# Stores of split activations issued by GpSimd instead of SyncE, one sample's exponentials on ScalarE, one sample loaded earlier

## Chip, cores and metric

One core of a Trainium2 chip runs the kernel. The metric is the device time of one execution in microseconds (us), median of the runs shown.

## The reference

The input is 16 samples of 256 tokens with 256 channels. Each sample goes through a bottleneck adapter (256 to 128, relu, 128 to 256, weights by the sample's profile number) with its residual and a layer norm, then through a mixture of experts in which every token is cut into 8 heads of 32 channels, and each head chooses 2 of 16 experts:

```python
z = jax.nn.relu(jnp.einsum('bsh,bhk->bsk', hidden, Wd) + bd)
y = hidden + jnp.einsum('bsk,bkh->bsh', z, Wu) + bu
...
t = (x @ Wm + bm).reshape(bs * L_ * H, HD)
w = jax.nn.softmax(t @ expert_emb, axis=-1)
topw, topi = jax.lax.top_k(w, K)
hmid = jax.nn.gelu(jnp.einsum('td,edi->tei', t, W1) + b1, approximate=False)
eo = jnp.einsum('tei,eio->teo', hmid, W2) + b2
comb = (jnp.take_along_axis(eo, topi[:, :, None], axis=1) * topw[:, :, None]).sum(axis=1)
return x + comb.reshape(bs, L_, d) @ Wo + bo
```

All of it is in float32.

## The kernel before, in words

**Tiling.** The kernel computes all 16 experts for every head and weights the results with a routing that is zero for 14 of them. A sample `s` has two halves `c` of four heads each; a half is a tile of 1024 columns (4 heads of 256 tokens). Its 16 experts come in four groups `g` of four. So a sample is 8 blocks, and block `k = 8 * s + 4 * c + g` is: four hidden multiplications (`hidden`, line 973, 128 x 1024 into a pair of PSUM banks each), four gelus on ScalarE (line 562), the expert multiplications (line 982) into one pair of banks, the weighting on VectorE with the bias and the routing `wb` (line 763, into `wout`), and the sum over experts on GpSimd (lines 470 and 475, into `total`, and 481 into `mixT`). There are 128 blocks.

**Preparation beside it.** Between the blocks TensorE does the small stages of later samples, by the list in `stage`: in the 8 blocks of pair `p` come `turn`, `heads0`, `heads1` and `logits` of sample p + 2, then `project0` of sample p - 1, `down` and `up` of sample p + 3, and `project1`. For the first pair the list is `FIRST_PAIR`. `turn` transposes the normalised rows `yn`; `scale_ynT` (VectorE, line 636) scales them into `ynT`. `rectify` is the relu after `down`. GpSimd adds the input and the upper bias into `xb` (line 437), which VectorE adds after `up` (line 604); GpSimd computes the inverse deviation (lines 442, 445), and VectorE normalises with it (line 623).

**Parts.** The hidden multiplication takes each activation as a high part (`hi`, ScalarE, line 536) and a low part (`lo`, GpSimd, line 457), stacked in 128 rows. The parts go to a scratch in DRAM (`store_parts`: two stores for `hi`, line 314, two for `lo`, line 317, 128 KB each) and come back stacked into `parts` (`load_parts`, line 336).

**Routing.** `choose` is a list of 19 steps on VectorE that finds the two best experts and their weights. `FIRST_STEPS` and `STEPS` say which steps stand in which block. For samples after the first the exponential is taken from a half-angle tangent (`half_angle` on ScalarE, line 556, five steps of VectorE: 5, 8, 12, 13 and 14); for sample 0 ScalarE computes it itself (line 550), between two loads of its function table (lines 572, 574). The finished `route` is transposed on TensorE (`turn_route`, line 924), copied on VectorE (`keep_route`, line 741), stored (`store_route`, line 340) and loaded, repeated over 32 rows a head, into `wb` (`load_wb`, line 360, four loads of 512 KB; for the first halves `load_wb_split`, line 350).

**What sets the order.** Each engine has its own program, written out by hand, and waits on semaphores. SyncE issues nearly all transfers in one queue, in program order: a wait there holds all that stands behind it. PSUM is four pairs of banks. `ring_order` gives every use its pair in the order of TensorE's program by `RING`; a use waits until what last lay in its pair has been drained: a hidden result by its gelu, an expert result by its weighting, a small stage by the engine that reads it. The transposed routing lies in the second bank of the pair of the small stage ahead of it.

```python
            load_wb_split(0, 1)
            store_parts(1)
            load_profile(4)
            load_parts(1, 0)
            store_route(1)
            load_wb_split(1, 0)
            store_parts(2)
            for p in range(1, SAMPLES):
...
                load_parts(p, 1)
                load_wb(p, 1)
                if real(p + 4):
                    load_sample(p + 4)
                if real(p + 2):
                    store_parts(p + 2)
```

Of the kernel before, what the change touches and what calls it, by code (L numbers as in the profile page):

```python
# [16 lines left out]
CC = D // P  # L17
# [22 lines left out]
FIRST_STEPS = {1: (0, 4), 2: (4, 8), 3: (8, 12), 4: (12, 16)}  # L40
# [34 lines left out]
def steps_done(s, step):  # L75

    first = CHOOSE - len(EXP_SKIPS)
    if s == 0:
        return step + 1 - len([n for n in EXP_SKIPS if n <= step])
    return first + CHOOSE * (s - 1) + step + 1  # L80
# [10 lines left out]
def turned_in(k):  # L91

    if k == 6:
        return 1
    s = k // BLOCKS + 1
    return s if k % BLOCKS == 5 and s > 1 and real(s) else None
# [57 lines left out]
def build(nc, x, xt, ids, prof, wm, bm, emb, w1, b1, w2, b2, wo, bo, ident, rank, out):  # L154
    with ExitStack() as ctx:
# [76 lines left out]
        route_stored, out_stored = sem("route_stored"), sem("out_stored")  # L232
        parts_loaded = [sem(f"parts_loaded{i}") for i in range(CC)]
# [53 lines left out]
        def _(sp):  # L287
# [23 lines left out]
            def store_parts(s):  # L311
                sp.wait_ge(hi_ready, s)
                for c in range(CC):
                    sp.dma_start(parts_d[s, c, 0].rearrange("d a t -> a d t"), hi[s % 2][:, c].bitcast(F32)).then_inc(parts_stored[s % 2][c], 16)  # L314
                for c in range(CC):
                    sp.wait_ge(lo_ready, 2 * s + c + 1)
                    sp.dma_start(parts_d[s, c, 1].rearrange("d a t -> a d t"), lo[s % 2][:, c].bitcast(F32)).then_inc(parts_stored[s % 2][c], 16)  # L317

# [6 lines left out]
            def store_first_parts():  # L325
                sp.wait_ge(first_hi_ready, 2)
                sp.dma_start(parts_d[0, 1, 0].rearrange("d a t -> a d t"), hi[0][:, 1].bitcast(F32)).then_inc(parts_stored[0][1], 16)
                sp.wait_ge(lo_ready, 2)
                sp.dma_start(parts_d[0, 1, 1].rearrange("d a t -> a d t"), lo[0][:, 1].bitcast(F32)).then_inc(parts_stored[0][1], 16)
# [95 lines left out]
        def _(pool):  # L425
# [21 lines left out]
            def low_parts(s):  # L447
                for c in range(CC):
# [4 lines left out]
                    if s == 2 and c == 0:  # L453
                        pool.wait_ge(parts_placed[0], PLACES)
                    else:
                        at_least(pool, parts_stored[s % 2][c], 32 * (s // 2 - (s % 2 == 0 and c == 0)))
                    nc.gpsimd.tensor_tensor(lo[s % 2][:, c], hT[s % 2][:, c], hi[s % 2][:, c].bitcast(F32), ALU.subtract).then_inc(lo_ready, 1)  # L457

# [31 lines left out]
            low_parts(1)  # L490
            for p in range(SAMPLES + 1):
                for g in range(BLOCKS):
# [20 lines left out]
        def _(act):  # L513
# [14 lines left out]
            def high_parts(s):  # L528
                act.wait_ge(small_drained[where[("heads0", s)]], drained[("heads0", s)])
                act.wait_ge(small_drained[where[("heads1", s)]], drained[("heads1", s)])  # L530
                for c in range(CC):
                    if s == 2 and c == 0:
                        act.wait_ge(parts_placed[0], PLACES)
                    else:
                        at_least(act, parts_stored[s % 2][c], 32 * (s // 2 - (s % 2 == 0 and c == 0)))
# [12 lines left out]
            def exponentials_0():  # L548
                wait_ldiff(act, 0)
                nc.scalar.activation(prob[:], ldiff[0][:], ACT.Exp).then_inc(tanh_ready, 1)  # L550
# [21 lines left out]
            nc.scalar.preload_act_table_set("exp_and_others")  # L572
            exponentials_0()
# [517 lines left out]
```

## Time and profile before

| | |
|---|---|
| runs (us) | 655.67, 655.54, 654.77 |
| median | 655.54 |
| profiled execution, its own time | 651.83 |
| its span, first to last instruction | 650.0 |
| mean granted clock of TensorE | 0.995 |

The profiled execution is one execution by itself; its span is what the trace shows, and the other 1.8 us lie outside of it. In the trace PE is TensorE's multiplications, PEld its weight loads, DVE VectorE, ACT ScalarE, POOL GpSimd, and SPq the queue of transfers that SyncE issues. A row of the timeline gives the start, the length, the engine, the line, what is written from what, and how many instructions were merged; in square brackets stands the idle time ahead of it and what ended that. The opening is what lies before some 125 us; behind it the samples follow each other alike, 8 blocks in about 38.5 us, until the last two.

### The profile page before, as it was taken

To read this page: it belongs to the slowest core of one execution; us is meant where nothing else is said; L and a number is where in the kernel's file an instruction comes from. 1 tells how busy PE (TensorE), PEld (TensorE's weight loads), DVE (VectorE), ACT (ScalarE), POOL (GpSimd) and SP (SyncE) were. 2 spreads that over 40 slices of the span, in tenths; PEclk is the share of its full clock that TensorE was granted. 3 is DMA by queue.
4 is the path that set the end of the run, shared out by engine and by line. 5 is a ranking of instruction groups with operands and counts; after the bars stand their busy time and mean duration, and the time that the engine had idled before them with its cause. 6 is when DMAs were issued, how large, how long until landed. Compare 5 with 4: busy or idle time off the path is not lost.

```text
span 650.0 us, 15018 instructions
## 1 busy us (share of the span) xinstructions
PE 635.3 (98%) x5774; PEld 404.6 (62%) x5774; DVE 534.0 (82%) x1071; ACT 554.6 (85%) x565; POOL 400.2 (62%) x389
## 2 busy tenths in 40 slices
PE   6989998999999999999999999999999999999998
PEld 4656565566666666666666666666666666655665
DVE  2789886888889898898988889898898989978444
ACT  2578886898898889889889898888988888999994
POOL 2246674566757566675766766666675666566673
PEclk9999998999999999999999999999999999999999
DMA  8687696969779594976949598694968759394940
GB/s 231 187 210 186 169 212 163 222 186 220 184 168 219 141 223 135 225 199 145 236 136 223 145 212 212 137 223 137 227 172 186 161 140 211 91 227 106 226 84 33
DMA packets 40465, 116.22 MB, mean 179 GB/s; under 512 B 6090, under 2 KB 27210, under 8 KB 36170
## 3 DMA queue, kind: packets, MB, share of 16 engines
q1 hardware_dynamic: 40010, 115.00, 74.4%
q8 instruction: 46, 0.75, 0.5%
q10 hardware_dynamic: 384, 0.26, 0.2%
q14 instruction: 25, 0.20, 0.1%
HBM read 100.30 MB, written 14.42 MB: 176 GB/s over the span
## 4 chain that ended last, share of the span: by engine, by line
PE 85%; DMA 4%; ACT 4%; DVE 3%; SPq 3%; issue 1%; ACTq 1%; DVEq 0%
PE psum L973 34%; PE psum L982 33%; PE psum L901 5%; PE psum L933 5%; ACT hid L562 2%; PE psum L870 2%; PE psum L915 2%; PE psum L879 2%; DMA wb<-route_scratch 2%; DVE wout L763 1%; PE psum L892 1%; SPq L317 1%; SPq L314 1%; DMA route_scratch<-routeT 1%; DMA hid<-in_w 1%
## 5 line engine op out<-in xcount | busy, mean ns | idle before, releaser
L562 ACT ACTIVATE hid<-psum,b_s 128x1024 f32<-128x1024 f32 x512 | 530.9, 1120 | 64.3 <-PE psum L973 64.3
L475 POOL TENSOR_TENSOR total<-total,wout 128x512 f32<-128x512 f32 x190 | 247.6, 1303 | 146.1 <-DVE wout L763 132.4
L973 PE MATMUL psum<-parts,w_s 128*128 128x512 f32 x1024 | 287.2, 418 | 5.9 <-DVE wout L763 2.2
L763 DVE SCALAR_TENSOR_TENSOR wout<-psum,b_s,wb 128x256 f32<-128x256 f32 x512 | 220.7, 478 | 73.4 <-PE psum L982 69.2
L982 PE MATMUL psum<-hid,w_s 128*32 128x256 f32 x4096 | 248.9, 384 | 0.3 <-ACT hid L562 0.3
L973 PEld LDWEIGHTS psum<-parts,w_s 128*128 128x128 f32 x1024 | 182.8, 188 | 62.8 <-ACT hid L562 19.1
L982 PEld LDWEIGHTS psum<-hid,w_s 128*32 128x32 f32 x4096 | 120.8, 110 | 114.2 <-ACT hid L562 45.5
L470 POOL TENSOR_TENSOR total<-wout 128x512 f32<-128x512 f32 x32 | 41.2, 1287 | 45.3 <-DVE wout L763 45.3
L457 POOL TENSOR_TENSOR lo<-hT,hi 128x256 fp32r<-128x256 f32 x32 | 23.1, 743 | 32.3 <-ACT hi L536 22.7
L901 PE MATMUL psum<-ynT,wm_s 128*128 128x256 f32 x128 | 36.7, 412 | 0.5 <-ACT ynT L525 0.5
L933 PE MATMUL psum<-wo_s,mixT 128*128 128x256 f32 x120 | 33.9, 405 | 0.0
L901 PEld LDWEIGHTS psum<-ynT,wm_s 128*128 128x128 f32 x128 | 22.7, 195 | 14.9 <-issue 6.2
L481 POOL TENSOR_TENSOR mixT<-total 128x256 f32<-128x256 f32 x32 | 28.0, 875 | 2.5
L933 PEld LDWEIGHTS psum<-wo_s,mixT 128*128 128x128 f32 x120 | 20.3, 189 | 13.9 <-issue 11.5
L437 POOL TENSOR_TENSOR xb<-xin,pf 128x256 f32<-128x256 f32 x32 | 22.8, 731 | 9.5 <-DMA xin<-in_x 9.5
L695 DVE RECIPROCAL e_den<-e_den 128x256 f32<-128x256 f32 x15 | 26.1, 1738 | 0.0
L623 DVE TENSOR_SCALAR yn<-y,mv,rstd 128x256 f32<-128x256 f32 x32 | 23.1, 762 | 2.1 <-POOL rstd L445 2.1
L463 POOL TENSOR_TENSOR xin<-xin,bo_s 128x256 f32<-128x256 f32 x32 | 22.8, 735 | 0.0
L704 DVE TENSOR_TENSOR t_two<-t_one,t_two 128x256 f32<-128x256 f32 x16 | 20.8, 1298 | 0.5
L713 DVE TENSOR_TENSOR prob<-e_q 128x256 f32<-128x256 f32 x15 | 20.4, 1360 | 0.5
L604 DVE TENSOR_TENSOR y<-psum,xb 128x512 f32<-128x512 f32 x16 | 11.0, 691 | 11.5 <-PE psum L879 11.2
L644 DVE TENSOR_SCALAR hT<-psum,bm_s 128x256 f32<-128x256 f32 x32 | 15.3, 478 | 5.9 <-PE psum L901 5.9
(64 smaller groups left out, 412.0 us busy)
## 6 DMA issues: line engine op xcount, KB each, us to landing
wb<-route_scratch SPq DMA_DIRECT2D x116, 512.0 KB, 8.8
parts<-parts_scratch SPq DMA_DIRECT2D x62, 256.0 KB, 6.3
xT<-in_xt SPq DMA_DIRECT2D x16, 256.0 KB, 12.7
pf<-in_prof SPq DMA_DIRECT2D x16, 256.0 KB, 11.4
xin<-in_x SPq DMA_DIRECT2D x16, 256.0 KB, 12.8
parts_scratch<-hi SPq DMA_DIRECT2D x31, 128.0 KB
parts_scratch<-lo SPq DMA_DIRECT2D x31, 128.0 KB
out_rows<-fin SPq DMA_DIRECT2D x15, 256.0 KB, 5.2
```

The costliest lines, as they stand in the source:

```text
L457: nc.gpsimd.tensor_tensor(lo[s % 2][:, c], hT[s % 2][:, c], hi[s % 2][:, c].bitcast(F32), ALU.subtract).then_inc(lo_ready, 1)
L470: nc.gpsimd.tensor_tensor(total[:], wout[:, 0, 0:HALF], wout[:, 0, HALF:COLS], ALU.add).then_inc(summed, 1)
L475: nc.gpsimd.tensor_tensor(total[:], total[:], wout[:, g, h * HALF:(h + 1) * HALF], ALU.add).then_inc(summed, 1)
L481: nc.gpsimd.tensor_tensor(mixT[s % 2][:, c], total[:, 0:TOK], total[:, TOK:HALF], ALU.add).then_inc(summed, 1)
L562: nc.scalar.activation(hid[k % 2][:, j], hidden_banks(n), ACT.Gelu, bias=b1_s[:, e:e + 1]).then_inc(gelu_done, 1)
L623: nc.vector.tensor_scalar(yn[:, t], y[:, t], mv[:, t, 0:1], rstd[:, t:t + 1], ALU.subtract, ALU.mult).then_inc(yn_ready, 1)
L695: last = v.reciprocal(e_den[:], e_den[:])
L763: last = nc.vector.scalar_tensor_tensor(out=wout[:, g, at:at + TOK], in0=expert_bank(k, h)[:, j * TOK:(j + 1) * TOK], scalar=b2_s[:, e:e + 1],
L901: last = nc.tensor.matmul(small_bank(f"heads{o}", s)[:, 0:TOK], wm_s[:, c, o * P:(o + 1) * P], ynT[:, c], start=(c == 0), stop=(c == CC - 1))
L933: last = nc.tensor.matmul(small_bank(f"project{t}", s)[:, 0:D], mixT[s % 2][:, c, t * P:(t + 1) * P], wo_s[:, c], start=(c == 0), stop=(c ...
L973: last = nc.tensor.matmul(hidden_banks(n)[:, cols], w1_s[:, e], parts[c][:, cols], start=True, stop=True)
L982: last = nc.tensor.matmul(expert_bank(k, h)[HD * a:HD * (a + 1), j * TOK:(j + 1) * TOK], w2_s[:, GE * (k % GROUPS) + 2 * h + j], hid[k % 2 ...
```

## The change

The stores of the parts of samples 1 to 15 move from SyncE to GpSimd, right behind the low parts. The stores of sample 0's second half stay on SyncE and get a semaphore of their own. SyncE loads sample 5 behind profile 4 instead of behind the second half of sample 1. The exponentials of sample 1 are computed by ScalarE as those of sample 0 were, behind the last gelu of block 3; `choose` leaves out its five steps for it, and `FIRST_STEPS` is cut anew. The transposes of sample 2 are scaled by ScalarE, behind the high parts of sample 1. The transposed routing of sample 1 comes in block 5 (behind `logits`) instead of block 6 (behind `up`).

```diff
-FIRST_STEPS = {1: (0, 4), 2: (4, 8), 3: (8, 12), 4: (12, 16)}
+FIRST_STEPS = {1: (0, 3), 2: (3, 7), 3: (7, 12), 4: (12, 19)}
...
 def turned_in(k):
-    if k == 6:
-        return 1
     s = k // BLOCKS + 1
-    return s if k % BLOCKS == 5 and s > 1 and real(s) else None
+    return s if k % BLOCKS == 5 and real(s) else None
...
             def load_parts(s, c):
-                sp.wait_ge(parts_stored[s % 2][c], 32 * (s // 2 + (s % 2 == 1 or c == 1)))
+                if s == 0:
+                    sp.wait_ge(first_stored, 32)
+                else:
+                    sp.wait_ge(parts_stored[s % 2][c], 32 * ((s + 1) // 2))
...
             load_wb_split(0, 1)
-            store_parts(1)
             load_profile(4)
+            load_sample(5)
             load_parts(1, 0)
             store_route(1)
             load_wb_split(1, 0)
-            store_parts(2)
             for p in range(1, SAMPLES):
...
-                if real(p + 4):
+                if p > 1 and real(p + 4):
                     load_sample(p + 4)
-                if real(p + 2):
-                    store_parts(p + 2)
...
+            def store_parts(s):
+                pool.wait_ge(hi_ready, s)
+                for part, rows in enumerate((hi[s % 2], lo[s % 2])):
+                    for c in range(CC):
+                        if part == 1:
+                            pool.wait_ge(lo_ready, 2 * s + c + 1)
+                        pool.dma_start(parts_d[s, c, part].rearrange("d a t -> a d t"), rows[:, c].bitcast(F32)).then_inc(parts_stored[s % 2][c], 16)
...
             low_parts(1)
+            store_parts(1)
...
                     if name == "logits":
                         low_parts(s)
+                        store_parts(s)
...
+            def exponentials(s):
+                nc.scalar.preload_act_table_set("exp_and_others")
+                wait_ldiff(act, s)
+                if s == 1:
+                    act.wait_ge(choose_step, steps_done(0, CHOOSE - 1))
+                nc.scalar.activation(prob[:], ldiff[s][:], ACT.Exp).then_inc(tanh_ready, 1)
+                nc.scalar.preload_act_table_set("gelu_and_others")
...
                         if j == 3 and k == 2:
                             high_parts(1)
-                        if j == 1 and k == 3:
-                            half_angle(1)
+                            scale_ynT(2)
+                        if j == 3 and k == 3:
+                            exponentials(1)
                         if j == 3 and k == 3:
                             rectify(3)
...
-                    if name == "turn":
+                    if name == "turn" and s > 2:
                         scale_ynT(s)
...
-                    if k == 5:
-                        choose(1, FIRST_STEPS[4][1], CHOOSE)
-                    if k == 6:
-                        keep_route(1)
-                    if g == 5 and p > 0 and real(p + 1):
+                    if g == 5 and real(p + 1):
                         keep_route(p + 1)
```

The first place is SyncE's queue from behind the routing loads of sample 0's second half to those of sample 1's second half (`wb1`, the last row); `parts_scratch<-hi` and `<-lo` are the stores, `xT`, `xin` and `pf` a sample's loads. Before:

```order
L314 DMA parts_scratch<-hi1 4x32x256 x2
L317 DMA parts_scratch<-lo1 4x32x256 x2
...
L304 DMA pf1<-in_prof 128x261
...
L304 DMA pf1<-in_prof 128x512
L336 DMA parts0<-parts_scratch 64x1024 x2
L340 DMA route_scratch<-routeT 128x256
L350 DMA wb0<-route_scratch 32x1024 x4
L350 DMA wb0<-route_scratch 32x3072 x4
L314 DMA parts_scratch<-hi0 4x32x256 x2
L317 DMA parts_scratch<-lo0 4x32x256 x2
L336 DMA parts1<-parts_scratch 64x1024 x2
L360 DMA wb1<-route_scratch 32x4096 x4
```

With the change:

```order
L303 DMA pf1<-in_prof 128x261
...
L303 DMA pf1<-in_prof 128x512
L290 DMA xT2<-in_xt 128x512
L295 DMA xin5<-in_x 128x2x256
...
L303 DMA pf2<-in_prof 128x261
...
L303 DMA pf2<-in_prof 128x512
L330 DMA parts0<-parts_scratch 64x1024 x2
L334 DMA route_scratch<-routeT 128x256
L344 DMA wb0<-route_scratch 32x1024 x4
L344 DMA wb0<-route_scratch 32x3072 x4
L330 DMA parts1<-parts_scratch 64x1024 x2
L354 DMA wb1<-route_scratch 32x4096 x4
```

The eight stores are gone from this stretch, and the loads of sample 5 (`xT2`, `xin5`, `pf2`) stand ahead of `parts0`.

The second place is GpSimd from the low parts of sample 1 (`lo1`) to the inverse deviation of sample 3 (`vareps`, `rstd`, the last two rows). Before:

```order
L457 TENSOR_TENSOR lo1<-hT1,hi1 128x256 x2
L470 TENSOR_TENSOR total<-wout 128x512
L475 TENSOR_TENSOR total<-total,wout 128x512 x4
L437 TENSOR_TENSOR xb<-xin3,pf0 128x256 x2
L475 TENSOR_TENSOR total<-total,wout 128x512 x2
L481 TENSOR_TENSOR mixT0<-total 128x256
L457 TENSOR_TENSOR lo0<-hT0,hi0 128x256 x2
L470 TENSOR_TENSOR total<-wout 128x512
L475 TENSOR_TENSOR total<-total,wout 128x512 x2
L442 TENSOR_TENSOR vareps<-mv,eps_s 128x2
L445 TENSOR_TENSOR rstd<-vareps,minus_half 128x2
```

With the change, as far as the first sum behind the stores of sample 2 (the rows behind it are as before):

```order
L450 TENSOR_TENSOR lo1<-hT1,hi1 128x256 x2
L458 DMA parts_scratch<-hi1 4x32x256 x2
L458 DMA parts_scratch<-lo1 4x32x256 x2
L471 TENSOR_TENSOR total<-wout 128x512
L476 TENSOR_TENSOR total<-total,wout 128x512 x4
L428 TENSOR_TENSOR xb<-xin3,pf0 128x256 x2
L476 TENSOR_TENSOR total<-total,wout 128x512 x2
L482 TENSOR_TENSOR mixT0<-total 128x256
L450 TENSOR_TENSOR lo0<-hT0,hi0 128x256 x2
L458 DMA parts_scratch<-hi0 4x32x256 x2
L458 DMA parts_scratch<-lo0 4x32x256 x2
L471 TENSOR_TENSOR total<-wout 128x512
```

The stores of samples 1 and 2 stand behind `lo1` and `lo0`, each time ahead of the sums into `total`.

The third place is ScalarE from the high parts of sample 1 (`hi1`) to the gelus of block 4, the last row (`hid0`); `th1` is the half-angle of sample 1. Before:

```order
L536 ACTIVATE hi1<-hT1 128x512
L562 ACTIVATE hid1<-psum,b1_s 128x1024 x2
L556 ACTIVATE th1<-ldiff1 128x256
L562 ACTIVATE hid1<-psum,b1_s 128x1024 x2
L519 ACTIVATE zT<-psum,pf0 128x256
L562 ACTIVATE hid0<-psum,b1_s 128x1024 x4
```

With the change:

```order
L541 ACTIVATE hi1<-hT1 128x512
L528 ACTIVATE ynT<-psum,pf2 128x256 x2
L571 ACTIVATE hid1<-psum,b1_s 128x1024 x4
L554 ACT_TABLE_LOAD
L558 ACTIVATE prob<-ldiff1 128x256
L559 ACT_TABLE_LOAD
L522 ACTIVATE zT<-psum,pf0 128x256
L571 ACTIVATE hid0<-psum,b1_s 128x1024 x4
```

The scaling of sample 2 is new behind `hi1`, the half-angle is gone, and two table loads and an exponential stand ahead of the relu of sample 3 (`zT`).

## Rows read from the trace of the kernel before

**Rows 1.** The page: busy time, share of the span, instructions.

```profile
PE 635.3 (98%) x5774; PEld 404.6 (62%) x5774; DVE 534.0 (82%) x1071; ACT 554.6 (85%) x565; POOL 400.2 (62%) x389
```

**Rows 2.** Busy time by stretch (PE, PEld, DVE, ACT, POOL; clock, DMA share, GB/s).

```profile
60.00:70.00 10.00, 9.23 (x87) 5.44 (x86) 8.24 (x23) 8.76 (x10) 4.90 (x6) 1.00 0.46 137
...
100.00:110.00 10.00, 8.28 (x64) 4.74 (x68) 7.87 (x18) 5.78 (x7) 4.52 (x5) 0.83 0.45 133
...
235.40:273.90 38.50, 38.50 (x366) 24.61 (x362) 33.83 (x68) 34.34 (x36) 25.18 (x25) 1.00 0.77 185
```

**Rows 3.** Timeline of PE, 41 to 123 (start, length, line, tiles, count, idle).

```profile
41.74 0.66 PE L892 MATMUL psum<-ident_s,yn 128*128 128x128 f32 x4
...
45.29 1.20 PE L973 MATMUL psum<-parts,w_s 128*128 128x512 f32 x4 [1.95 <-DVE ynT L636]
...
52.08 1.93 PE L982 MATMUL psum<-hid,w_s 128*32 128x256 f32 x32
...
67.26 0.71 PE L973 MATMUL psum<-parts,w_s 128*128 128x512 f32 x2 [0.77 <-DVE routeT L741]
...
98.60 0.38 PE L924 MATMUL psum<-ident_s,route 128*128 128x128 f32 x2
...
106.31 1.13 PE L879 MATMUL psum<-pf,zT 128*128 128x256 f32 x4
...
122.90 1.20 PE L973 MATMUL psum<-parts,w_s 128*128 128x512 f32 x4 [0.43 <-DVE wout L763]
```

**Rows 4.** Timeline of PE in a later sample.

```profile
256.89 0.38 PE L924 MATMUL psum<-ident_s,route 128*128 128x128 f32 x2
...
260.93 1.13 PE L879 MATMUL psum<-pf,zT 128*128 128x256 f32 x4
```

**Rows 5.** Timeline of SP's queue and DVE, 67 to 100.

```profile
67.14 0.34 SPq L340 DMA_DIRECT2D route_scratch<-routeT  x1
...
81.45 1.91 SPq L360 DMA_DIRECT2D wb<-route_scratch  x4
...
100.01 1.66 DVE L763 SCALAR_TENSOR_TENSOR wout<-psum,b_s,wb 128x256 f32<-128x256 f32 x4 [3.06 <-DMA wb<-route_scratch]
```

**Rows 6.** Timeline of ACT, 13 to 55.

```profile
13.91 1.00 ACT L525 ACTIVATE ynT<-psum,pf 128x256 f32<-128x256 f32 x2
...
23.25 1.28 ACT L572 ACT_TABLE_LOAD   x1 [5.17 <-issue]
...
24.54 0.42 ACT L550 ACTIVATE prob<-ldiff 128x256 f32<-128x256 f32 x1
...
50.31 0.48 ACT L519 ACTIVATE zT<-psum,pf 128x256 f32<-128x256 f32 x1 [2.13 <-PE psum L870]
...
50.78 4.13 ACT L562 ACTIVATE hid<-psum,b_s 128x1024 f32<-128x1024 f32 x4
```

**Rows 7.** Timeline of SP's queue: stores of the low parts, opening and later.

```profile
47.36 8.10 SPq L317 DMA_DIRECT2D parts_scratch<-lo  x2
...
246.89 1.09 SPq L317 DMA_DIRECT2D parts_scratch<-lo  x2
```

**Rows 8.** Timeline of POOL and DVE in a later sample.

```profile
251.36 2.71 POOL L475 TENSOR_TENSOR total<-total,wout 128x512 f32<-128x512 f32 x2 [1.57 <-DVE wout L763]
...
254.91 1.41 POOL L437 TENSOR_TENSOR xb<-xin,pf 128x256 f32<-128x256 f32 x2
...
262.10 0.69 DVE L604 TENSOR_TENSOR y<-psum,xb 128x512 f32<-128x512 f32 x1 [0.15 <-PE psum L879]
```

**Rows 9.** Busy time of POOL alone, 43.3 to 67.1.

```profile
43.30:67.10 23.80, 16.73 (x16) 1.00 0.82 198
```

**Rows 10.** Timeline of POOL, DVE and PE, 67 to 74.

```profile
67.61 0.70 POOL L445 TENSOR_TENSOR rstd<-vareps,minus_half 128x2 f32<-128x2 f32 x1
...
71.02 1.85 DVE L623 TENSOR_SCALAR yn<-y,mv,rstd 128x256 f32<-128x256 f32 x2
...
73.68 0.66 PE L892 MATMUL psum<-ident_s,yn 128*128 128x128 f32 x4
```

More of the change, by code:

```diff
@@ L75, in steps_done @@
 def steps_done(s, step):
[L77 to L80, printed above, removed]
+    taken = CHOOSE - len(EXP_SKIPS)
+    if s < 2:
+        return taken * s + step + 1 - len([n for n in EXP_SKIPS if n <= step])
+    return 2 * taken + CHOOSE * (s - 2) + step + 1
 def small_stages(k):
@@ L232, in build @@
         route_stored, out_stored = sem("route_stored"), sem("out_stored")
+        first_stored = sem("first_stored")
         parts_loaded = [sem(f"parts_loaded{i}") for i in range(CC)]
@@ L309, in load_sample @@
                 load_profile(s)
[L311 to L317, printed above, removed]
             def place_first_parts():
@@ L326, in store_first_parts @@
                 sp.wait_ge(first_hi_ready, 2)
-                sp.dma_start(parts_d[0, 1, 0].rearrange("d a t -> a d t"), hi[0][:, 1].bitcast(F32)).then_inc(parts_stored[0][1], 16)
+                sp.dma_start(parts_d[0, 1, 0].rearrange("d a t -> a d t"), hi[0][:, 1].bitcast(F32)).then_inc(first_stored, 16)
                 sp.wait_ge(lo_ready, 2)
-                sp.dma_start(parts_d[0, 1, 1].rearrange("d a t -> a d t"), lo[0][:, 1].bitcast(F32)).then_inc(parts_stored[0][1], 16)
+                sp.dma_start(parts_d[0, 1, 1].rearrange("d a t -> a d t"), lo[0][:, 1].bitcast(F32)).then_inc(first_stored, 16)
             def load_parts(s, c):
-                sp.wait_ge(parts_stored[s % 2][c], 32 * (s // 2 + (s % 2 == 1 or c == 1)))
+                if s == 0:
+                    sp.wait_ge(first_stored, 32)
+                else:
+                    sp.wait_ge(parts_stored[s % 2][c], 32 * ((s + 1) // 2))
                 at_least(sp, hidden_done, EXPERTS * (CC * (s - 1) + c + 1))
@@ L454, in low_parts @@
                         pool.wait_ge(parts_placed[0], PLACES)
+                    elif s == 2:
+                        pool.wait_ge(first_stored, 32)
                     else:
-                        at_least(pool, parts_stored[s % 2][c], 32 * (s // 2 - (s % 2 == 0 and c == 0)))
+                        at_least(pool, parts_stored[s % 2][c], 32 * ((s - 1) // 2))
                     nc.gpsimd.tensor_tensor(lo[s % 2][:, c], hT[s % 2][:, c], hi[s % 2][:, c].bitcast(F32), ALU.subtract).then_inc(lo_ready, 1)
+            def store_parts(s):
[5 more added lines that the diff above has]
+                        pool.dma_start(parts_d[s, c, part].rearrange("d a t -> a d t"), rows[:, c].bitcast(F32)).then_inc(parts_stored[s % 2][c], 16)
             def bias_residual(s):
@@ L533, in high_parts @@
                         act.wait_ge(parts_placed[0], PLACES)
+                    elif s == 2:
+                        act.wait_ge(first_stored, 32)
                     else:
-                        at_least(act, parts_stored[s % 2][c], 32 * (s // 2 - (s % 2 == 0 and c == 0)))
+                        at_least(act, parts_stored[s % 2][c], 32 * ((s - 1) // 2))
                 nc.scalar.activation(hi[s % 2][:].rearrange("p c t -> p (c t)"), hT[s % 2][:].rearrange("p c t -> p (c t)"),
@@ L546, in high_w1 @@
                 nc.scalar.activation(w1_s[:], w1_raw, ACT.Identity).then_inc(w1_high, 1)
-            def exponentials_0():
-                wait_ldiff(act, 0)
-                nc.scalar.activation(prob[:], ldiff[0][:], ACT.Exp).then_inc(tanh_ready, 1)
+            def exponentials(s):
[5 more added lines that the diff above has]
+                nc.scalar.preload_act_table_set("gelu_and_others")
             def half_angle(s):
@@ L571, in _ @@
             place(act, 0, 1, 1, lo[0][:, 0])
-            nc.scalar.preload_act_table_set("exp_and_others")
-            exponentials_0()
-            nc.scalar.preload_act_table_set("gelu_and_others")
+            exponentials(0)
             for p in range(SAMPLES):
@@ L714, in choose_two @@
                 if n == 15:
-                    if s == 0:
-                        dve.wait_ge(tanh_ready, 1)
+                    if s < 2:
+                        dve.wait_ge(tanh_ready, s + 1)
                     else:
@@ L734, in choose @@
                 for n in range(first, end):
-                    if s > 0 or n not in EXP_SKIPS:
+                    if s > 1 or n not in EXP_SKIPS:
                         choose_two(s, n)
```

## Prediction

> **What bounds the kernel now.** The first view is the page's busy times: TensorE is busy 635.3 of 650.0 us [rows 1], so at most some 15 us can be had at all, and only where TensorE stands still. The second, busy time by stretch, says where that is: in a later sample TensorE is busy 38.50 of 38.50 us, while between 60 and 70 and between 100 and 110 it is not [rows 2]. Nothing that VectorE, ScalarE, GpSimd or SyncE does in the later samples can shorten them; there the change can only cost. The third view, TensorE's timeline with what ended its waits, gives the opening's four losses [rows 3]:
>
> - 1.95 us at 45.29: the bank of the third multiplication of block 3 holds sample 2's transposes until VectorE has scaled them (line 636).
> - 0.77 us at 67.26: a bank holds the transposed routing of sample 1 until line 741 has copied it.
> - Around 101.7: from the routing's transposes at 98.60 to the next `up` at 106.31 lie 7.71 us; the same piece takes 4.04 in a later sample, 256.89 to 260.93 [rows 4]. That is 3.67 lost. VectorE stood 3.06 before 100.01 for `wb` [rows 5], and the granted clock of this stretch is 0.83 [rows 2], so a part of it is not waiting but multiplications at the lower of the two levels (1.2 and 2.4 GHz).
> - 0.43 us at 122.90, behind VectorE again.
>
> Together 6.8 us. A fourth view, SyncE's queue, says why `wb` was late: the loads for the second half of sample 1 were issued at 81.45 [rows 5], behind the four stores and the reloads of the parts, though the buffer was free as soon as block 7 was weighted. How a full queue holds this engine is seen at 47.36, where two stores took 8.10 us to issue; later two such take 1.09 [rows 7].
>
> **The change, part by part.**
>
> *Scaling of sample 2's transposes goes to ScalarE.* The transposes end at 42.40 [rows 3] and the two scalings take 1.00 there [rows 6], so the bank is free at 43.4 instead of 45.29. That is worth 1.9 us, for the moment.
>
> *Exponentials of sample 1 on ScalarE.* Two table loads of 1.28 and one exponential of 0.42 [rows 6] replace one half-angle and, on VectorE, five steps. They stand after the last gelu of block 3 and ahead of the rectification of sample 3. From 43.4 four gelus (4.13, [rows 6]) end at 47.55; loads and exponential end at 50.55, the rectification (0.48) at 51.05, against 50.79 before. The last multiplication of block 4 needs the rectified bank, so TensorE, there at some 50.1, waits about 1.0. The next gelu (4.13 / 4 = 1.03) ends at 52.1, and the expert multiplications of block 3 need the banks that it frees; before, they began at 52.08 [rows 3]. So the 1.9 us are given back whole, and I count **0** for both edits together. The bounds: +1.9 if TensorE kept all, -1.9 if the new wait brings the lower clock.
>
> *Routing of sample 1 is turned a block earlier.* With 14 steps for 19 the choice ends before `logits` of sample 2, whose bank then holds the transposes; the copy follows two differences that VectorE does anyway. The bank is next needed by the fourth multiplication of block 6, which waited before for the same two differences and found them done; only the copy is added. The wait at 67.26 goes: **0.77**. The store of the routing, issued at 67.14 [rows 5], can go some 6 us earlier, if SyncE is there. Its wait ahead of it is now for the parts' stores from another queue, and sample 5's four transfers (0.25 + 0.25 + 0.25 + 0.13, about 0.9 MB by their shapes) stand before it. Sixteen engines were busy 0.46 of the stretch from 60 to 70 [rows 2], which is room for 5.4 us of transfers, so I cost these loads at nothing; without that room they would delay `wb` by 0.9 MB at 185 GB/s [rows 2], 4.9 us.
>
> *Stores leave SyncE.* The loads that were issued at 81.45 then wait only for block 7's weights. Its expert multiplications end where the transposes of 73.68 begin [rows 10], 0.8 earlier now, and the weights take about 1 us more: 74. The loads are 7 us earlier where 3.06 plus the 0.8 gained above are needed. The third and fourth loss go: **3.67 + 0.43 = 4.10**. If transfers stay late, nothing of it comes.
>
> *Stores arrive on GpSimd.* No row shows a transfer issued there. Call its time on GpSimd X. Below stands SyncE's 1.09 / 2 = 0.55 for the same store, above SyncE with its queue full, 8.10 / 2 = 4.05 [rows 7]. An addition of GpSimd over a tile of the same size takes 1.41 / 2 = 0.7 [rows 8]. I take 1.0, a little above both near rows, since the full queue is SyncE's and not GpSimd's; both ends stay for the range. The Trainium skill, page "DMA: Bandwidth & Descriptors", section "Latency and other measured facts", puts the first byte of a transfer from GpSimd at about 1 us, against 0.6 from SyncE or ScalarE; an estimate of four stores by that page is 4 us, and the sum would stay as it is.
>
> What covers 4X per sample: behind the stores GpSimd has two group sums, `mixT` and `xb`; `xb` ended at 256.32 and VectorE took it at 262.10, and GpSimd had 1.57 idle on the way [rows 8]. So 4X up to 5.78 + 1.57 = 7.35 is hidden, X up to **1.84**. In the opening two sets of stores stand ahead of sample 3's inverse deviation. GpSimd's work from 43.3 to there is 16.73 [rows 9]; the deviation ends at 68.31 [rows 10], 1.21 after that stretch; and VectorE must start to normalise by 71.0, that is 1.85 ahead of the transposes, which are due 0.8 before 73.68 [rows 10]. 43.3 + 16.73 + 8X + 1.21 = 71.0 gives X = **1.22**. At 1.0 both covers hold.
>
> **Sum:** 0 + 0.77 + 4.10 = 4.87 us. Against the profiled execution's own 651.83 that makes 646.96. The runs shown have a median of 655.54, 3.7 above it; the difference is taken from the median, and gives 650.6.
>
> **The rivals.**
>
> *The new wait lowers the clock.* At 101.7 a wait of under 2 us was followed by the lower level [rows 2]; the one at 45.29 was not, as 1.93 for the expert multiplications at 52.08 shows [rows 3]. If the waits of 1.0 and 0.5 behind the exponentials do it, about half of the 3.67, some 1.9, is lost again: 652.5.
>
> *Transfers stay late.* The change moves the same bytes through the same 16 engines, and puts 0.9 MB ahead of the routing. If that takes the room between 60 and 70, `wb` lands as before and only 0.77 is left: 654.8, no change. Against it speaks the share of 0.46 [rows 2], and the 7 us that the issue moves. The Trainium skill has this rule on the page "DMA: Bandwidth & Descriptors", section "Issuing engines are not separate DMA queues": several issuers save only the time of issuing, which is usually small beside the transfer. By that rule alone this rival's time would hold; the 8.10 us for two issues is the row against it [rows 7].
>
> *GpSimd late in the opening.* With X at 1.5, 8 x (1.5 - 1.22) = 2.2 us come back where VectorE waits for the deviation of sample 3: 652.9.
>
> *GpSimd late in every sample: slower.* From X = 1.85 VectorE waits for `xb` in each of 12 samples, everything behind it on VectorE (weights, copies) waits too, and TensorE with it. The opening's 8 x 0.62 = 5.0 has eaten the gain by then. At X = 2.0 it is 8 x 0.78 + 12 x 4 x 0.16 = 13.9 us: 664.6; at the upper bound of 4.05 over 100 us. For it: no row prices these stores, and GpSimd builds them in its own time. Against it: X must be over three times SyncE's.
>
> **How the numbers follow.** Forecast 0.50; lower clock 0.14; late opening on GpSimd 0.12; late transfers 0.10; slower 0.14. About 0.2%, 1.3 us, can be told from no change. Partly late transfers still gain (0.03 of the 0.10), so faster is 0.50 + 0.14 + 0.12 + 0.03 = 0.79, same 0.07, slower 0.14. The range goes from 648.7, where all 6.8 us are gained, to 654.3, short of no gain; it leaves out the slower case and the worst of the late transfers. The far end of X is outside by its chance.
>
> **What would show it.** After the change: no wait of TensorE at 43 to 45, but one of about 1.0 near 50 and 0.5 near 52 with two table loads before it on ScalarE; none for the routing's copy; `wb` of sample 1's second half issued near 74 and VectorE without a wait for it near 97; the granted clock 1.00 from 100 to 110; GpSimd's stores near 1 us each, `xb` ready ahead of line 604's counterpart. The prediction is wrong if GpSimd's stores hold it for more than 1.22 us each, if TensorE waits for `wb` again, or if the later samples take other than 38.5 us.

## The result, and the profile after

The change takes 647.65 us (median of 4 runs, 646.98 to 648.44) where the kernel before takes 655.4 (4 runs, 654.77 to 655.67): the ratio is 0.9884, with an interval of 0.9862 to 0.9905. That is 7.75 us faster, more than the 4.9 forecast and below the range. The profiled execution of the change took 647.01 us. Against the profiled execution of before, 651.83, it is 4.82 faster, where the sum said 4.87. So the first question is why the medians are further apart than the two traces.

The page of the change, to read against [rows 1] (busy time, share, instructions), then its rows on the stores (busy time in all and mean ns of one; KB of one and median us from issue to landing):

```profile
PE 633.5 (98%) x5774; PEld 404.1 (63%) x5774; DVE 536.5 (83%) x1064; ACT 557.7 (86%) x569; POOL 440.0 (68%) x449
...
L458 POOL DMA_DIRECT2D parts_scratch<-hi x30 | 21.9, 730 | 0.0
...
parts_scratch<-hi POOLq DMA_DIRECT2D x30, 128.0 KB, 5.0
parts_scratch<-lo POOLq DMA_DIRECT2D x30, 128.0 KB, 5.7
```

A store of a high part holds GpSimd for 0.73 us on average, one of a low part for 0.69 (the X of the prediction, taken as 1.0). From issue to landing the medians are 5.0 and 5.7 us; the slowest store, in the opening, took 16.6.

Busy time by stretch of the change, columns as in [rows 2]:

```profile
60.00:70.00 10.00, 10.00 (x93) 6.19 (x91) 8.78 (x22) 9.00 (x10) 8.70 (x11) 1.00 0.79 240
100.00:110.00 10.00, 10.00 (x94) 6.31 (x96) 8.51 (x21) 8.97 (x11) 6.18 (x6) 1.00 0.90 196
235.40:273.90 38.50, 38.50 (x366) 24.59 (x358) 33.97 (x67) 34.35 (x36) 28.36 (x29) 1.00 0.82 186
```

TensorE is full in both stretches that had gaps, at a granted clock of 1.00, and the later samples still take 38.50. Its timeline in the change, against [rows 3]:

```profile
43.84 1.20 PE L977 MATMUL psum<-parts,w_s 128*128 128x512 f32 x4 [0.17 <-ACT ynT L528]
44.97 1.93 PE L986 MATMUL psum<-hid,w_s 128*32 128x256 f32 x32
...
51.38 0.74 PE L977 MATMUL psum<-parts,w_s 128*128 128x512 f32 x2 [1.09 <-ACT zT L522]
52.48 1.93 PE L986 MATMUL psum<-hid,w_s 128*32 128x256 f32 x32 [0.36 <-ACT hid L571]
...
98.08 0.38 PE L928 MATMUL psum<-ident_s,route 128*128 128x128 f32 x2
...
102.12 1.13 PE L883 MATMUL psum<-pf,zT 128*128 128x256 f32 x4
```

The wait of 1.95 is down to 0.17; in its place stand 1.09 for the rectification and 0.36 for the next gelu. From the routing's transposes to `up` it is now 102.12 - 98.08 = 4.04, as in a later sample. The wait for the routing's copy and the one at 122.90 are gone. ScalarE shows why TensorE waits near 51, against [rows 6]:

```profile
47.82 1.28 ACT L554 ACT_TABLE_LOAD   x1
49.12 0.42 ACT L558 ACTIVATE prob<-ldiff 128x256 f32<-128x256 f32 x1
49.55 1.28 ACT L559 ACT_TABLE_LOAD   x1
50.85 0.47 ACT L522 ACTIVATE zT<-psum,pf 128x256 f32<-128x256 f32 x1
```

SyncE's queue in the change, against [rows 5]:

```profile
61.43 1.10 SPq L330 DMA_DIRECT2D parts<-parts_scratch  x2
62.58 1.86 SPq L334 DMA_DIRECT2D route_scratch<-routeT  x1
...
74.32 1.74 SPq L354 DMA_DIRECT2D wb<-route_scratch  x4
```

The loads of `wb` for sample 1's second half go out at 74.32 instead of 81.45, and VectorE does not wait for them. SyncE issues nothing between 50.9 and 61.43: the reload of the parts waits there until GpSimd's stores of sample 1, issued at 43.45 to 46.4, have landed.

### The profile page after: what moved, and what is told of

Its sections match the earlier page's. It is cut to its first block, busy times and chain, and to the rows that moved or that the text cites. A ratio compares the mean times of both kernels' runs of the same rounds, so it can differ in the third digit from the quotient of the medians.

```text
span 645.2 us, 15016 instructions
## 1 busy us (share of the span) xinstructions
PE 633.5 (98%) x5774; PEld 404.1 (63%) x5774; DVE 536.5 (83%) x1064; ACT 557.7 (86%) x569; POOL 440.0 (68%) x449
## 4 chain that ended last, share of the span: by engine, by line
PE 91%; ACT 5%; DMA 1%; ACTq 1%; DVE 1%; SPq 1%; issue 0%; DVEq 0%
PE psum L977 36%; PE psum L986 36%; PE psum L905 5%; PE psum L937 5%; ACT hid L571 3%; PE psum L919 2%; PE psum L883 2%; PE psum L874 2%; PE psum L896 1%; DMA hid<-in_w 1%; ACTq L280 1%; PE psum L942 1%; PE psum L928 0%; ACT L559 0%; ACT L554 0%
## 5 line engine op out<-in xcount | busy, mean ns | idle before, releaser
L937 PEld LDWEIGHTS psum<-wo_s,mixT 128*128 128x128 f32 x120 | 20.3, 189 | 13.9 <-issue 11.5
L428 POOL TENSOR_TENSOR xb<-xin,pf 128x256 f32<-128x256 f32 x32 | 20.4, 659 | 10.2 <-DMA xin<-in_x 10.2
L703 DVE RECIPROCAL e_den<-e_den 128x256 f32<-128x256 f32 x14 | 24.3, 1736 | 0.0
L458 POOL DMA_DIRECT2D parts_scratch<-hi x30 | 21.9, 730 | 0.0
L738 DVE TENSOR_TENSOR route<-t_q,t_rz 128x256 f32<-128x256 f32 x16 | 20.2, 1263 | 0.6
```

Of the source, the lines that this page charges most:

```text
L703: last = v.reciprocal(e_den[:], e_den[:])
L937: last = nc.tensor.matmul(small_bank(f"project{t}", s)[:, 0:D], mixT[s % 2][:, c, t * P:(t + 1) * P], wo_s[:, c], start=(c == 0), stop=(c ...
```

## Experiments

Start times on TensorE (and the end of the span), from the timelines of three executions of before and two of the change, show where executions of one kernel differ:

| | `logits` of sample 1 | experts of block 3 | `turn` of sample 3 | `up` of sample 4 | end |
|---|---|---|---|---|---|
| before | 38.27 | 52.08 | 73.68 | 106.31 | 650.0 |
| before, second profile | 38.81 | 54.36 | 75.97 | 108.76 | 652.6 |
| before, third profile | 38.70 | 53.24 | 74.86 | 107.31 | 651.4 |
| change | 38.47 | 52.48 | 73.23 | 102.12 | 645.2 |
| change, second profile | 40.67 | 54.54 | 76.11 | 105.00 | 648.2 |

By the steps of the prediction, the differences between the first and the fourth line are -0.4 to block 3, +0.85 from there to `turn` (forecast 0.77), +3.74 from there to `up` (3.67) and +0.6 behind it (0.43). In the change's second profile the piece from block 3 to `turn` is 76.11 - 54.54 = 21.57, as long as in before (21.60) and 0.8 longer than in the first; the reason stands below, where that profile is read.

**The kernel before, again.** No edit. 

> The kernel before, unchanged, for a second trace and the spans of its timed executions. Theory A (the opening holds all of it, and varies): the executions lie between 651 and 656 us, the spans go with them (time less span stays 1.8), and in a slower trace the extra wait is before 125 us, at the weighting that waits for wb, while a later sample stays at 38.5 us. Theory B (the extra 3.7 us of the other executions are spread over the run): a later sample takes 38.7 us or more in a slower trace. Theory C (they lie outside the span): spans near 650 in all.

Measured: 655.36 (12 runs, 652.96 to 656.48), ratio 0.9999 (0.9983 to 1.0015); the profiled one took 654.37, and time less span is 1.8 us, as in every execution here. Timeline of TensorE in this trace, then busy time by stretch, and the multiplications behind the wait in the first profile of before:

```profile
45.92 1.20 PE L973 MATMUL psum<-parts,w_s 128*128 128x512 f32 x4 [1.95 <-DVE ynT L636]
47.05 3.58 PE L982 MATMUL psum<-hid,w_s 128*32 128x256 f32 x32
```

```profile
46.00:48.00 2.00, 2.00 (x16) 1.09 (x20) 1.97 (x4) 1.30 (x2) 1.86 (x2) 0.76 1.01 245
48.00:50.00 2.00, 2.00 (x24) 0.89 (x20) 1.42 (x3) 0.81 (x1) 0.27 (x1) 0.50 1.15 284
```

```profile
46.42 1.93 PE L982 MATMUL psum<-hid,w_s 128*32 128x256 f32 x32
```

The wait is the same 1.95 as in [rows 3], but the granted clock behind it is 0.50, the lower of the two levels, and the expert multiplications take 3.58 instead of 1.93: the same wait costs 1.65 more here. So the extra lies before 125 us, as Theory A had it, but at this wait and not at the weighting that waits for `wb`.

**Stores back on SyncE**, the rest of the change kept. 

> The change with the parts' stores back on SyncE, the rest of it kept. Theory A: the loads of wb for sample 1's second half go out at 81 or later again and VectorE waits for them near 97; 3 to 7 us of the 7.75 are lost, 651 to 655 us. Rival (the early load of sample 5 and the early routing did it): under 1 us is lost, 648 to 649 us.

```diff
...
+            store_parts(1)
             load_profile(4)
...
+            store_parts(2)
             for p in range(1, SAMPLES):
...
+                if real(p + 2):
+                    store_parts(p + 2)
```

Measured: 651.17 (6 runs), ratio 0.993 (0.991 to 0.995), 3.4 above the 647.78 of the next kernel, which is all but the change itself and was measured beside it. Timeline of TensorE, of VectorE and of SyncE's queue:

```profile
72.19 2.13 PE L979 MATMUL psum<-parts,w_s 128*128 128x512 f32 x8 [2.10 <-DMA parts<-parts_scratch]
...
92.34 1.90 PE L979 MATMUL psum<-parts,w_s 128*128 128x512 f32 x7 [1.04 <-DMA parts<-parts_scratch]
```

```profile
101.96 1.66 DVE L773 SCALAR_TENSOR_TENSOR wout<-psum,b_s,wb 128x256 f32<-128x256 f32 x4 [1.60 <-DMA wb<-route_scratch]
```

```profile
85.23 1.91 SPq L362 DMA_DIRECT2D wb<-route_scratch  x4
```

The stores in SyncE's queue delay the reload of the parts and `wb`, whose loads go out at 85.23 instead of 74.32: which engine issues the stores is worth 3.4 us. The Trainium skill's rule (page "DMA: Bandwidth & Descriptors", section "Issuing engines are not separate DMA queues") is that several issuers save only the time of issuing, which is usually small beside the transfer. The time of issuing is what is saved here, but it is not small: in this trace two stores of low parts, at 48.19, held SyncE's queue for 8.92 us, more than the 5.0 and 5.7 us that a store of the change takes from issue to landing in the median.

**Sample 5 loaded late**, as before. 

> The change with sample 5 loaded at its old place. Theory A: the early load costs or gives under 0.7 us, 647 to 648.4 us, since the engines have room between 60 and 70. Rival (the early load clears the way for wb of sample 2): VectorE waits for wb near 120 again, 0.4 to 3 us lost.

```diff
-            load_sample(5)
...
-                if p > 1 and real(p + 4):
+                if real(p + 4):
```

Measured: 647.78 (5 runs), ratio 0.9883 (0.9861 to 0.9904), the change's own. The early load neither gives nor costs anything that can be measured, so this kernel stands for the change in the comparisons with its neighbours.

**The ScalarE part undone**: half-angle for sample 1, routing turned in block 6, sample 2's transposes scaled by VectorE. 

> The change without its ScalarE part: half-angle of sample 1, scaling of sample 2's transposes on VectorE, routing of sample 1 turned in block 6, as before. Stores and early load kept. Theory A: the waits of 1.95 at 45 and 0.77 at 67 come back, those of 1.09 and 0.36 near 51 go: 648.4 to 649.2 us, 1 us lost; the rest of the gain stays. Rival (the early routing is what makes wb early): 3 us or more lost.

```diff
...
-                            scale_ynT(2)
-                        if j == 3 and k == 3:
-                            exponentials(1)
+                        if j == 1 and k == 3:
+                            half_angle(1)
...
+                    if k == 6:
+                        keep_route(1)
```

Measured: 650.69 (6 runs), ratio 0.9928 (0.9907 to 0.9949), 2.9 above the 647.78 of the kernel with sample 5 late; the two do not overlap (649.43 to 652.06 against 647.34 to 648.82). Timeline of TensorE, then the granted clock (last column but two) behind the wait:

```profile
46.65 2.08 PE L982 MATMUL psum<-parts,w_s 128*128 128x512 f32 x4 [2.54 <-DVE ynT L645]
48.66 2.38 PE L991 MATMUL psum<-hid,w_s 128*32 128x256 f32 x32
...
70.44 0.71 PE L982 MATMUL psum<-parts,w_s 128*128 128x512 f32 x2 [1.27 <-DVE routeT L750]
```

```profile
46.00:50.00 4.00, 3.35 (x21) 1.87 (x25) 3.90 (x6) 2.19 (x3) 3.70 (x5) 0.57 1.08 267
```

The wait for VectorE's scaling is back, again with the lower level behind it: 2.08 and 2.38 instead of 1.20 and 1.93, which is 1.33 beside the 2.54 of standing. Theory A expected 1 us lost: the two waits are longer than in before (2.54 and 1.27 for 1.95 and 0.77), and the lower clock comes on top. The rival's ground is not borne out either: VectorE does not wait for `wb` in this trace.

**Only the exponentials undone** (and with them the routing, turned in block 6 again); the scaling stays on ScalarE. 

> The changed kernel with sample 1's half-angle and its routing in block 6 as before, but the scaling of sample 2's transposes on ScalarE as in the change. Theory A: the wait at 45 is gone without the exponentials' 1.4 us of waits behind, but VectorE's five steps are back, the routing ends 2 us or more later against TensorE, and the wait for its copy grows from 0.77 to 2 to 3 us: 648 to 650 us. Rival (the exponentials are not needed once the scaling has moved): 646 to 647.5 us, faster than the change.

The diff is the one above, with `scale_ynT(2)` kept. Measured: 650.64 (6 runs), ratio 0.9939 (0.9914 to 0.9963), a little above the range of Theory A. The wait for `ynT` is gone, but VectorE now has five more steps to do, and TensorE waits for it, here and in three shorter waits of 0.21 to 0.29 for weightings before it:

```profile
67.74 0.73 PE L983 MATMUL psum<-parts,w_s 128*128 128x512 f32 x2 [0.44 <-DVE wout L773]
69.76 0.70 PE L983 MATMUL psum<-parts,w_s 128*128 128x512 f32 x2 [1.28 <-DVE routeT L751]
```

The wait for the routing's copy is 1.28, not the 2 to 3 expected. By the ratios (0.9928 with both parts undone, 0.9939 with one) the scaling on ScalarE gives nothing that can be measured unless the exponentials, which take those steps from VectorE, move too.

**Before, with TensorE kept busy in the wait.** Four multiplications of zeros into a bank that nobody reads then stand ahead of the one that waits. 

> The kernel before with four multiplications of zeros (into a bank that nobody reads) ahead of the third multiplication of block 3, where TensorE waits 1.95 us for VectorE's scaling. The wait itself stays. Theory A (most executions of the kernel before take the lower clock behind this wait, which costs 1.65 us and which the change avoids): 653.0 to 654.0 us, 1.2 to 1.9 below the kernel before, the granted clock 1.00 from 46 to 52, the expert multiplications behind it 1.93 us. Rival (the extra of the usual executions comes from transfers): no change, 655 us.

```diff
+            def fill(n):
+                for _ in range(n):
+                    nc.tensor.matmul(psum[:, 1, 0:TOK], zeros[:, 0:P], zeros[:], start=True, stop=True)
...
+                        if GE * k + j == 14:
+                            fill(4)
```

Measured: 653.75 (12 runs), ratio 0.9979 (0.9962 to 0.9996): 1.3 us faster (0.3 to 2.5 by the interval), though TensorE does more work and still gets the bank no earlier. Timeline of TensorE (each multiplication of zeros counts as two there), and below it, for comparison, the row of before's first profile that answers the one at 103.88:

```profile
44.36 1.89 PE L1007 MATMUL psum<-zeros 128*128 128x256 f32 x8
46.48 1.20 PE L973 MATMUL psum<-parts,w_s 128*128 128x512 f32 x4 [0.23 <-DVE ynT L636]
47.61 1.93 PE L982 MATMUL psum<-hid,w_s 128*32 128x256 f32 x32
...
102.75 1.20 PE L973 MATMUL psum<-parts,w_s 128*128 128x512 f32 x4 [1.71 <-DVE wout L763]
103.88 1.93 PE L982 MATMUL psum<-hid,w_s 128*32 128x256 f32 x32
...
124.59 1.20 PE L973 MATMUL psum<-parts,w_s 128*128 128x512 f32 x4 [2.69 <-DVE wout L763]
```

```profile
103.13 3.25 PE L982 MATMUL psum<-hid,w_s 128*32 128x256 f32 x32
```

A gain without a shorter wait points to the clock, but not to one place. In this trace the upper level also stands behind the wait of 1.71 near 102, where all three profiles of before have the lower one (3.25, 3.43 and 3.47 us for the multiplications that take 1.93 here), while the wait at 124.59, for `wb`, is 2.69 instead of 0.43 to 0.53. So the 1.3 us are not shown to be the price of the lower clock behind the wait of 1.95.

**The change, again, and with its new wait filled** by two such multiplications (`fill(2)` at hidden multiplication 19). 

> The changed kernel, unchanged, for a second trace. Theory A: 647 to 648.5 us; the waits of 1.09 and 0.36 near 51 are there, with the clock at 1.00 behind them in this trace too; where the time is above 647.5, the difference lies before 40 us. Rival (the changed kernel too takes the lower clock behind these waits at times): a trace with the expert multiplications near 53 at over 2.5 us.

> The changed kernel with two multiplications of zeros (into a bank that nobody reads) ahead of the last multiplication of block 4, where TensorE waits 1.09 us for the rectification. Theory A: the clock there is at its upper level anyway, so no change: 647 to 648.5 us. Rival (some executions of the changed kernel take the lower clock there): 0.3 to 1 us faster.

Measured: 648.41 (5 runs, ratio 0.9898, 0.9875 to 0.9922) and 648.07 (5 runs, 0.9892, 0.9869 to 0.9915): the same. The waits of 1.09 and 0.36 cost what they last; behind them the clock is 1.00 in both traces of the change and in the filled one. But the second profile has another wait:

```profile
72.19 2.12 PE L977 MATMUL psum<-parts,w_s 128*128 128x512 f32 x8 [1.15 <-DMA parts<-parts_scratch]
```

GpSimd's first store of a low part of sample 1 went out at 47.09 here and landed 16.39 us later; the reload of the parts, which waits for it, was issued at 63.49, and TensorE waited for the reload. The 16 engines were full meanwhile (a share of 0.98 or more in all but one of the stretches of 2 us from 40 to 62). So of the 3.0 us between the spans of the two profiles 2.2 lie before 40 us, as expected, and 0.8 at this wait.

**GpSimd held longer by each store.** One addition, or two, into a tile that nobody reads. 

> The change with one more GpSimd addition of 128 x 256 (0.74 us by its like in the trace of the change) behind each of the 60 stores, into a tile that nobody reads: a store with it holds GpSimd for 0.73 + 0.74, some 1.5 us. If the covers of the prediction are right (1.22 us a store in the opening, 1.84 in a later sample), the opening loses 8 x 0.28 = 2.2 us where VectorE waits for the deviation of sample 3, the later samples stay at 38.5, and the time is 1.5 to 2.5 above the change, 649.2 to 650.2. If GpSimd has more room than reckoned, the time stays within 0.7 of the change. If it has less, VectorE waits for GpSimd in every sample, and the time is 654 or more.

> The same with two additions behind each store, some 2.2 us a store. If the covers of the prediction are right, the opening loses 8 x 1.0 = 8 us and each of 12 later samples 4 x 0.36 = 1.4, in all some 25: 668 to 678, with VectorE waiting for xb in every sample and TensorE behind it. If GpSimd has more room in the later samples than reckoned, only the opening loses, and the time is 651 to 657. If GpSimd's time is hidden anyway, it stays within 1 of the change.

```diff
                         pool.dma_start(parts_d[s, c, part].rearrange("d a t -> a d t"), rows[:, c].bitcast(F32)).then_inc(parts_stored[s % 2][c], 16)
+                        at_least(pool, spare_done, 1 * (4 * (s - 1) + 2 * part + c) + 0)
+                        nc.gpsimd.tensor_tensor(spare[:], zeros[:], zeros[:], ALU.add).then_inc(spare_done, 1)
```

Measured: 650.23 (6 runs, ratio 0.9925, 0.9904 to 0.9947) and 668.8 (5 runs, 1.0209, 1.0184 to 1.0234). Timeline of GpSimd with one addition, and of VectorE:

```profile
63.16 0.71 POOL L459 DMA_DIRECT2D parts_scratch<-hi  x1
63.89 0.62 POOL L461 TENSOR_TENSOR spare<-zeros 128x256 f32<-128x256 f32 x1
64.44 0.71 POOL L459 DMA_DIRECT2D parts_scratch<-hi  x1
...
68.31 1.28 POOL L474 TENSOR_TENSOR total<-wout 128x512 f32<-128x512 f32 x1
```

```profile
73.44 2.77 DVE L634 TENSOR_SCALAR yn<-y,mv,rstd 128x256 f32<-128x256 f32 x2 [1.66 <-POOL rstd L437]
```

Four stores take 68.31 - 63.16 = 5.15, so X is 1.29, less than the 1.5 expected, and the opening already waits 1.66; by the prediction's cover it should wait 8 x 0.07 = 0.6. The loss of 2.2 us (against the 648.03 of the next kernel, measured beside it) is the one expected, but by luck: a smaller X met a smaller cover. With two additions X is 1.99 (four from 66.29 to 74.25). Where VectorE waited for GpSimd with two additions (us in total, times, longest), and TensorE's timeline behind the longest such wait and at two `up` further on, a sample apart:

```profile
DVE y L617 <- POOL xb L429: 13.5, 12, 1.4
DVE yn L636 <- POOL rstd L437: 10.0, 4, 7.8
```

```profile
82.11 1.11 PE L901 MATMUL psum<-ident_s,yn 128*128 128x128 f32 x4 [7.51 <-DVE yn L636]
82.88 3.76 PE L982 MATMUL psum<-parts,w_s 128*128 128x512 f32 x8
...
231.23 1.13 PE L888 MATMUL psum<-pf,zT 128*128 128x256 f32 x4
...
270.56 1.13 PE L888 MATMUL psum<-pf,zT 128*128 128x256 f32 x4
```

VectorE waits for `xb` 12 times, and a later sample takes 270.56 - 231.23 = 39.33 instead of 38.50. That is the slower rival, made on purpose: 12 x 0.83 = 10 us in the samples; the rest of the 20.8 us (668.8 against 648.03), some 10.8, is left for the opening.

**Rectification of sample 3 on VectorE.** 

> The change with the rectification of sample 3 back on VectorE, behind the copy of the heads in block 3. TensorE's waits of 1.09 and 0.36 near 51 and 52 are then only the next gelu's, some 0.8 to 1.0 in all: 0.4 to 0.6 less, and 646.9 to 647.8, less than two runs can tell apart; the waits in the trace have to tell it. If VectorE takes the rectification late behind its choice steps, the wait stays or grows, up to 1 us more.

```diff
-                        if j == 3 and k == 3:
-                            rectify(3)
...
                         keep_heads(s, int(name[-1]))
+                    if k == 3:
+                        rectify(3)
```

Measured: 648.03 (6 runs), ratio 0.9893 (0.9871 to 0.9914), no different from the change. In the trace the two waits became one of 1.41, and from the experts behind the wait for `ynT` to those of block 3 it is 53.62 - 46.48 = 7.14 instead of 52.48 - 44.97 = 7.51: 0.4 gained in this piece, less than the medians can tell.

**The kernel before, a third profile.** 

> The kernel before, unchanged, for a third profile of it. If the profiled execution on which the sum was made was an unusually fast one, and the lower clock behind the wait of 1.95 us is what usual executions have, the expert multiplications of block 3 take some 3.5 us here too, and the execution 654 to 656. If the second profile was the exception, they take 1.93, and the execution is near 652.

Measured: 653.18 in its one run. TensorE's timeline:

```profile
46.46 1.20 PE L973 MATMUL psum<-parts,w_s 128*128 128x512 f32 x4 [1.98 <-DVE ynT L636]
47.59 1.93 PE L982 MATMUL psum<-hid,w_s 128*32 128x256 f32 x32
```

The lower level does not follow here. (The expectation names these multiplications block 3's; they are the ones right behind the wait, block 2's.) So it is not what all usual executions have: one trace of before in three shows it at this place. What the executions without a trace do can only be guessed from their mean granted clock, which was 0.995, 0.990 and 0.992 in the three profiles, in their order, the second being the one with the lower level here. The 45 timed runs of before that stood beside these experiments, by that clock:

| mean granted clock | 0.995 | 0.992 | 0.990 | 0.987 |
|---|---|---|---|---|
| runs | 13 | 11 | 16 | 5 |
| mean time, us | 653.74 | 654.91 | 655.70 | 657.72 |

Their median is 655.02. At 0.990 or lower are 21 of the 45, but none of the 12 with the filled wait (0.992 and 0.995) and none of the 9 of the change (0.994 to 0.997). The mean does not tell the place: the lower level near 102 and in the stretch from 10 to 20 counts in it too. The profiled 651.83, at 0.995, is below every one of the 45.

## Why the prediction was wrong

**The first term, and the step from the trace to the median.** This is what failed. The prediction counted 0 for the scaling and the exponentials together: the wait of 1.95 removed and the waits brought in are about as long, and it priced both by their length; the lower clock was a risk to it for the new waits alone. Then it took the 4.87 from the median, as if the 3.7 us between the trace and the median belonged to both kernels. In the change only 0.64 of them are left (647.65 against 647.01).

The evidence that the wait of 1.95 does not lower the clock was read at the wrong row and in one trace. 52.08 is block 3, almost 7 us behind the wait; right behind it stands 46.42, which also takes 1.93. The second profile shows the difference: 3.58 right behind the wait, and 1.94 at block 3 again.

What the runs show instead: the two parts, each undone alone, cost 2.9 us (ScalarE's part, forecast 0 + 0.77) and 3.4 us (the stores, forecast 4.10). Together that is 6.3 of the 7.18 by which the kernel measured beside them, with sample 5 late, stood below before (647.78 against 654.96). So ScalarE's part was put some 2.1 too low and the stores some 0.7 too high. By the trace with ScalarE's part undone, 1.33 us is the lower clock behind the wait, and the two waits themselves are 0.59 and 0.50 longer than in the profile on which the sum was made (2.54 for 1.95, 1.27 for 0.77), for a reason that is not shown. One profile of before in three has the lower clock too, 1.65 us; behind the change's waits it stands in none of its traces. How often it comes without a profile, and so how much of the 2.1 it is on average, is not shown: the filled wait gains 1.3, but not at this place alone.

What is left open is the rest of the 2.9 us by which the gain of 7.75 exceeds the forecast. The trace of before was faster than every timed execution of it, and 1.9 below the mean of those at its own clock of 0.995. In the later measurements the change stood 6.65 below before (648.41 against 655.06), so not all of the 7.75 may need explaining.

**The steps that held.** The scaling of `ynT`: the wait is 0.17. The new waits: 1.09 and 0.36 for forecast 1.0 and 0.5. The routing's turn: 0.85 for 0.77 in the first pair of profiles; in the second profile of the change the late reload takes it back. The stores off SyncE: 3.74 and 0.6 for 3.67 and 0.43, with `wb` issued at 74.32 for 74. The route store went out at 62.58, 4.6 us earlier than before where some 6 were forecast, behind the reload that waits for GpSimd's stores, and without effect. Sample 5's loads cost nothing that can be measured.

**The rivals.** The new wait did not lower the clock. Transfers did not stay late as that rival had it: `wb` came in time in both profiles of the change, and what the stores do to SyncE's queue is shown by putting them back, 3.4 us. But they were late at another place, which the prediction named without a price ("Its wait ahead of it is now for the parts' stores from another queue"): the stores took 16.4 us to land in the second profile, and the reload behind them cost TensorE 1.15. GpSimd was late neither for sample 3's deviation nor for `xb` in a later sample at X = 0.73; the mechanism is real, though. The opening's cover is smaller than the 1.22 reckoned: at X = 1.29 it was overrun by 1.66, so 1.29 - 1.66 / 8 = 1.08. The later samples' cover of 1.84 lies, as it should, between 1.29 (38.5 us a sample) and 1.99 (39.33). At X = 2.0 the prediction priced the loss at 13.9, 6.2 in the opening and 7.7 in the samples; the run shows 20.8, some 10.8 and 10.0. In the opening the smaller cover is some 8 x 0.14 = 1.1 of the difference, and the lower level behind the long wait another 1.5 or so (3.76 for eight multiplications that take 2.29 otherwise); the rest stays open.

## What to carry to other kernels

Before a sum from one trace is taken from a median, look where that execution stands among all of them, in time and in mean granted clock; where it is the fastest, take a second profile, since the waits that it shows as harmless may not be so in the others. Price a wait of TensorE by its length and by the work behind it at the lower level, the second with a share; here two short waits (1.09 and 0.36) had the upper level behind them in every trace, and one of 1.95 the lower in one of three. Look for the clock at the row right behind the wait. And where a queue's issues block, moving some to an engine with slack is worth what stands behind them in the queue, here 3.4 us, not what the issues themselves take. The moved transfers still have to land, though: price the wait of whoever needs them, here up to 16.4 us from issue to landing.

## What was unexpected of the hardware

The same wait of TensorE, 1.95, 1.95 and 1.98 us in three executions of one program, was followed by the lower clock in one of them, so that 32 small multiplications took 3.58 us instead of 1.93; the granted clock of the stretch from 10 to 20, 0.83, 0.66 and 0.66, where the second is the one concerned, does not tell them apart. And a store issued by GpSimd held it for 0.7 to 0.8 us even at 43 to 46, where the 16 engines were full (a share of 1.03 from 40 to 50); in before, SyncE had needed 8.10 for two at 47.36. In the change GpSimd's issue did not block on the transfers ahead of it; its stores there landed late instead, up to 16.6 us after their issue. The Trainium skill, page "DMA: Bandwidth & Descriptors", section "Latency and other measured facts", puts the first byte from GpSimd at about 1 us. No row here shows the first byte by itself: an issue row is 0.73, and the medians until the whole 128 KB have landed are 5.0 and 5.7.
